# Weighted sum of an attention kernel in two visits per step, and deeper rings for the shifted scores

**Trace summary.** How to read it: one execution, slowest core, us unless ns; L and a number is a source line. 1 busy time by engine, 2 the same in 40 slices (tenths; PEclk the granted TensorE clock), 3 DMA queues, 4 the chain that set the end, 5 groups by cost and what they waited for, 6 DMA issues and landing times.

```text
span 987.0 us, 20513 instructions
## 1 busy us (share of the span) xinstructions
PE 866.8 (88%) x7026; PEld 551.7 (56%) x7026; DVE 724.9 (73%) x1395; ACT 690.5 (70%) x992; POOL 259.2 (26%) x207
## 2 busy tenths in 40 slices
PE   3559999999989899999999899999989989999854
PEld 2315555665656566665666556565656656565533
DVE  4227778878777978878777978787777976788651
ACT  2457777877868787877878687776867786776521
POOL 6524012512143212612124212522130310101012
PEclk9669999999989999999999999998989998999995
DMA  4599999999899989999899989999799998999300
GB/s 129 145 347 361 349 363 308 355 352 338 259 357 331 346 291 300 361 350 339 253 358 356 313 304 296 339 357 317 260 336 310 348 317 247 358 362 315 97 16 15
DMA packets 130429, 292.48 MB, mean 296 GB/s; under 512 B 15754, under 2 KB 35832, under 8 KB 130352
## 3 DMA queue, kind: packets, MB, share of 16 engines
q1 hardware_dynamic: 73776, 150.72, 47.1%
q10 hardware_dynamic: 49152, 130.70, 37.6%
q0 software_dynamic: 7424, 9.97, 3.4%
HBM read 139.12 MB, written 133.58 MB: 276 GB/s over the span
## 4 chain that ended last, share of the span: by engine, by line
PE 57%; DMA 14%; DVE 12%; ACT 7%; issue 7%; POOL 1%; ACTq 1%; SPq 0%; DVEq 0%; POOLq 0%
PE ps_turn L730 17%; DMA s_shifted<-scratch_raw 13%; PE ps_out L745 10%; PE ps_key L718 10%; PE ps_pos L706 8%; DVE s_shifted L1205 8%; PE ps_side L682 2%; PE ps_side L635 2%; ACT s_raw L936 2%; PE ps_side L692 2%; DVE s_shifted L1209 1%; PE ps_side L642 1%; ACT s_probs_t L956 1%; ACT s_hidden L927 1%; ACT L927 1%
## 5 line engine op out<-in xcount | busy, mean ns | idle before, releaser
L1205 DVE CUSTOM_DVE_ANT_0 s_shifted<-ps_key,s_shifted 128x708 f32<-128x708 f32 (+1 forms) x384 | 342.7, 892 | 158.6 <-PE ps_key L718 128.9
L956 ACT ACTIVATE s_probs_t<-ps_turn 118x768 f32<-118x768 f32 (+1 forms) x384 | 292.0, 760 | 116.3 <-PE ps_turn L730 107.6
L936 ACT ACTIVATE s_raw<-ps_pos 128x708 f32<-128x708 f32 (+1 forms) x375 | 285.7, 762 | 76.5 <-PE ps_pos L706 69.7
L730 PE MATMUL ps_turn<-s_ident,s_shifted 128*118 128x128 f32 (+1 forms) x2304 | 308.6, 271 | 12.9 <-ACT s_probs_t L956 10.3
L730 PEld LDWEIGHTS ps_turn<-s_ident,s_shifted 128*118 128x118 f32 (+1 forms) x2304 | 263.2, 140 | 57.2 <-issue 23.2
L1209 DVE TENSOR_SCALAR s_shifted<-s_shifted,s_top 128x708 f32<-128x708 f32 (+1 forms) x384 | 267.3, 696 | 13.7
L718 PE MATMUL ps_key<-s_k_pack,s_q_pack 96*128 96x354 bf16 (+1 forms) x768 | 186.1, 324 | 29.5 <-DVE s_top L1205 28.6
L706 PE MATMUL ps_pos<-s_pos_pack,s_q_pack 99*128 99x354 bf16 (+1 forms) x750 | 184.1, 328 | 20.6 <-ACT s_raw L936 15.6
L745 PE MATMUL ps_out<-s_probs_t,s_v_ones 118*32 118x256 f32 (+1 forms) x2304 | 176.7, 381 | 0.6 <-ACT s_probs_t L956 0.6
L718 PEld LDWEIGHTS ps_key<-s_k_pack,s_q_pack 96*128 96x128 bf16 (+1 forms) x768 | 70.5, 102 | 95.8 <-DVE s_top L1205 53.4
L706 PEld LDWEIGHTS ps_pos<-s_pos_pack,s_q_pack 99*128 99x128 bf16 (+1 forms) x750 | 60.5, 104 | 102.8 <-issue 61.4
(11 more groups left out here) (157 smaller groups left out, 673.4 us busy)
## 6 DMA issues: line engine op xcount, KB each, us to landing
scratch_raw<-s_raw ACTq DMA_DIRECT2D x160, 709.0 KB, 7.6
s_shifted<-scratch_raw SPq DMA_DIRECT2D x80, 1416.0 KB, 10.7
scratch_raw<-s_raw ACTq DMA_DIRECT2D x32, 443.1 KB
s_shifted<-scratch_raw SPq DMA_DIRECT2D x16, 885.0 KB
s_k_pack<-s_parts SPq DMA_DIRECT2D x96, 88.5 KB, 7.2
s_patches<-patches POOLq DMA_DIRECT2D x8, 588.0 KB
s_q_pack<-s_parts SPq DMA_DIRECT2D x96, 48.0 KB, 5.0
s_q_pack<-s_parts SPq DMA_DIRECT2D x96, 40.5 KB, 7.9
```

What stands on the lines that cost most here:

```text
L730: last = pe.transpose(tiles3(ps_turn, ROWS)[0:TP, j // 3, j % 3, 0:rows], shifted[n // GROUP % SHIFT_RING][0:rows, hh, j * TP:(j + 1) * TP ...
L936: act.activation(raw[w % RAW_RING][0:rows, hh, 1:SEQ + 1].rearrange("p (a n) -> p a n", a=2), bank[0:rows, :, 0:HALF], ACT.Copy).then_inc( ...
L956: act.activation(probs_t[m % 2][0:TP, hh, :, at:at + rows].rearrange("p (a b) n -> p a b n", a=2), tiles3(ps_turn, ROWS)[0:TP, :, :, 0:row ...
L1205: dve.tensor_tensor_reduce(out=both, in0=ps_key[0:rows, :, 0:HALF], in1=both, scale=1.0, scalar=-3.0e38, op0=ALU.add, op1=ALU.max, accum_o ...
```

**Old kernel.**

| | before |
|---|---|
| median of 3 runs | 985.36 us (983.16 to 998.33) |
| profiled execution: its time, its span | 988.92 us, 987.0 us |
| PE busy | 866.8 us (88%) |
| VectorE busy | 724.9 us (73%) |
| ScalarE busy | 690.5 us (70%) |
| DMA moved | 292.48 MB, mean 296 GB/s |
| chain that ended last | PE 57%, DMA 14%, DVE 12%, ACT 7%, issue 7% |
| weighted sum, L745 | 2304 matmul instructions, 176.7 us busy |

**Computes.**

```python
content = einsum('bhnd,bhmd->bhnm', q + u_bias, k)
pos_score = einsum('bhnd,mhd->bhnm', q + v_bias, p)
# relative_shift: pad one column in front, read the rows again at a width of one less
padded = pad(pos_score, (1, 0)).reshape(B, H, M + 1, N)
pos_score = padded[:, :, 1:].reshape(B, H, N, M)
attn = softmax((pos_score + content) * scale, axis=-1)
out = einsum('bhnm,bhmd->bhnd', attn, v)
```

**Change tried.** The weighted sum goes by steps: one step's four slots, 128 query columns (68 in the sixth step), in two visits of three chunks each, in the slots with n % 4 = 3 and n % 4 = 1. `probs_t` is halved (two buffers of 128 columns); the space goes to a fourth `shifted` buffer and two more raw pairs. LEAD goes from 18 to 22. ScalarE reads `ps_out` once a step, ahead of the exponential of slots with n % 4 = 2. The slots of one side job (turning the heads) move from 9, 10, 11 to 7, 8, 9. The matmuls stay the same in number of products; in instructions there are twice as many, each on half the columns.

```diff
-LEAD = 18
+LEAD = 22
 LAG = 2
-PV_FROM = 2
-COLS = 2 * ROWS
+VISIT = TILES // 2
-RAW_RING = 4
+RAW_RING = 6
-SHIFT_RING = 3
+SHIFT_RING = 4
-AT_HEADS = (9, 10, 11)
+AT_HEADS = (7, 8, 9)
...
-        probs_t = [sb(f"probs_t{i}", [128, GROUP, TILES, COLS]) for i in range(2)]
+        probs_all = sb("probs_t", [128, 2, GROUP, TILES, ROWS])
+        probs_t = [probs_all[:, i] for i in range(2)]
...
                 last = 2 * (k + (1 if t < STEPS - 1 else 0)) + 1
-                for w in range(last - RAW_RING + 1, last + 1):
+                for w in range(2 * k, last + 1):
                     sp.wait_ge(raw_stored[w % RAW_RING], count(b, 16 * PAIRS_B // RAW_RING, 16 * (w // RAW_RING + 1)))
...
-            def weigh(b, m, j):
+            def weigh(b, k, j0):
+                u, cols_ = k // STEPS, rows_of(k % STEPS)
+                if j0 == 0:
+                    pe.wait_ge(expd, count(b, SLOTS_B, GROUP * (k + 1)))
+                    if (used := count(b, STEPS_B, k)) is not None:
                         pe.wait_ge(out_read, used)
                     pe.wait_ge(v_spread, count(b, UNITS, u + 1))
-                for hh in range(GROUP):
-                    last = pe.matmul(ps_out[hh * VW:(hh + 1) * VW, 0:cols_], v_ones[u % UNITS][:, j, hh, :],
-                                     probs_t[m % 2][0:TP, hh, j, 0:cols_], start=(j == 0), stop=(j == TILES - 1))
+                for j in range(j0, j0 + VISIT):
+                    for hh in range(GROUP):
+                        last = pe.matmul(ps_out[hh * VW:(hh + 1) * VW, 0:cols_], v_ones[u % UNITS][:, j, hh, :],
+                                         probs_t[k % 2][0:TP, hh, j, 0:cols_], start=(j == 0), stop=(j == TILES - 1))
...
             def tail(b, n):
                 if exists(b, n - LAG, SLOTS_B):
                     turn(b, n - LAG)
-                j = n % THIRD - PV_FROM
-                if 0 <= j < TILES and exists(b, n - THIRD, SLOTS_B):
-                    weigh(b, n // THIRD - 1, j)
+                if n % GROUP == 3 and exists(b, n - GROUP, SLOTS_B):
+                    weigh(b, n // GROUP - 1, 0)
+                if n % GROUP == 1 and exists(b, n - 2 * GROUP, SLOTS_B):
+                    weigh(b, n // GROUP - 2, VISIT)
...
             def tail(b, n):
+                if n % GROUP == 2 and exists(b, n - 2 * GROUP - 2, SLOTS_B):
+                    read_out(b, n // GROUP - 2)
                 if exists(b, n - LAG, SLOTS_B):
                     exponentials(b, n - LAG)
-                if n % THIRD == 0 and exists(b, n - 2 * THIRD, SLOTS_B):
-                    read_out(b, n // THIRD - 2)
```

More of the change, by code:

```diff
@@ L128 @@
 STEPS_B = UNITS * STEPS
-THIRD = 2 * GROUP
-THIRDS_U = SLOTS_U // THIRD
-THIRDS_B = UNITS * THIRDS_U
-LEAD = 18
+LEAD = 22
 LAG = 2
-PV_FROM = 2
-COLS = 2 * ROWS
+VISIT = TILES // 2
 PAIR = 2
-RAW_RING = 4
+RAW_RING = 6
 PAIRS_B = SLOTS_B // PAIR
-SHIFT_RING = 3
+SHIFT_RING = 4
 EARLY_EMB, EARLY_TURN, EARLY_SQUARE = 4, 8, 16
@@ L214, in layer @@
         minus_half = sb("minus_half", [TP, TILES])
-        early = probs_t[1][:].rearrange("p h j n -> p (h j n)")
+        early = probs_all[:].rearrange("p i h j n -> p (i h j n)")
         pe_t = early[:, 0:SEQ]
@@ L475, in spread_v @@
                 pool.wait_ge(emptied["v"], reached("v", b, 1))
-                if (used := count(b, THIRDS_B, THIRDS_U * (g - 1))) is not None:
+                if (used := count(b, STEPS_B, STEPS * (g - 1))) is not None:
                     pool.wait_ge(weighed, used)
@@ L648, in turn_heads @@
                 bank = fill("heads", b, c, bank)
-                pe.wait_ge(out_read, count(b, THIRDS_B, THIRDS_B))
+                pe.wait_ge(out_read, count(b, STEPS_B, STEPS_B))
                 for i in range(2):
@@ L733, in turn @@
                 last.then_inc(turned, 1)
-            def weigh(b, m, j):
[L737 to L741, removed]
+            def weigh(b, k, j0):
[3 more added lines that the diff above has]
+                    if (used := count(b, STEPS_B, k)) is not None:
                         pe.wait_ge(out_read, used)
                     pe.wait_ge(v_spread, count(b, UNITS, u + 1))
-                for hh in range(GROUP):
-                    last = pe.matmul(ps_out[hh * VW:(hh + 1) * VW, 0:cols_], v_ones[u % UNITS][:, j, hh, :],
-                                     probs_t[m % 2][0:TP, hh, j, 0:cols_], start=(j == 0), stop=(j == TILES - 1))
-                if j == TILES - 1:
+                for j in range(j0, j0 + VISIT):
+                    for hh in range(GROUP):
+                        last = pe.matmul(ps_out[hh * VW:(hh + 1) * VW, 0:cols_], v_ones[u % UNITS][:, j, hh, :],
+                                         probs_t[k % 2][0:TP, hh, j, 0:cols_], start=(j == 0), stop=(j == TILES - 1))
+                if j0 + VISIT == TILES:
                     last.then_inc(weighed, 1)
@@ L836, in _ @@
             last_b = BATCH - 1
-            for n in range(SLOTS_B, SLOTS_B + THIRD):
+            for n in range(SLOTS_B, SLOTS_B + GROUP + 2):
                 tail(last_b, n)
@@ L948, in exponentials, with read_out @@
             def exponentials(b, n):
-                m, t, hh = n // THIRD, n // GROUP % STEPS, n % GROUP
+                k, t, hh = n // GROUP, n // GROUP % STEPS, n % GROUP
                 rows = rows_of(t)
                 act.wait_ge(turned, count(b, SLOTS_B, n + 1))
-                if n % THIRD == 0:
-                    if (used := count(b, THIRDS_B, m - 1)) is not None:
+                if hh == 0:
+                    if (used := count(b, STEPS_B, k - 1)) is not None:
                         act.wait_ge(weighed, used)
-                at = t % 2 * ROWS
-                act.activation(probs_t[m % 2][0:TP, hh, :, at:at + rows].rearrange("p (a b) n -> p a b n", a=2),
+                act.activation(probs_t[k % 2][0:TP, hh, :, 0:rows].rearrange("p (a b) n -> p a b n", a=2),
                                tiles3(ps_turn, ROWS)[0:TP, :, :, 0:rows], ACT.Exp, scale=SCALE).then_inc(expd, 1)
[L959 to L964, removed]
+            def read_out(b, k):
+                g, t = k // STEPS % UNITS, k % STEPS
+                rows = rows_of(t)
+                act.wait_ge(weighed, count(b, STEPS_B, k + 1))
+                if t == 0:
+                    if (used := count(b, 3, 3 * (k // STEPS_B))) is not None:
                         act.wait_ge(filled["heads"], used)
-                act.activation(out_t[g][:, k * ROWS:k * ROWS + cols_], ps_out[:, 0:cols_],
+                act.activation(out_t[g][:, t * ROWS:t * ROWS + rows], ps_out[:, 0:rows],
                                ACT.Copy).then_inc(out_read, 1)
             def tail(b, n):
+                if n % GROUP == 2 and exists(b, n - 2 * GROUP - 2, SLOTS_B):
+                    read_out(b, n // GROUP - 2)
                 if exists(b, n - LAG, SLOTS_B):
                     exponentials(b, n - LAG)
-                if n % THIRD == 0 and exists(b, n - 2 * THIRD, SLOTS_B):
-                    read_out(b, n // THIRD - 2)
             def side_jobs(b, n):
@@ L1053, in _ @@
             last_b = BATCH - 1
-            for n in range(SLOTS_B, SLOTS_B + THIRD + 1):
+            for n in range(SLOTS_B, SLOTS_B + GROUP + 3):
                 tail(last_b, n)
```

**Predicted.** TensorE was taken to set the pace. From 985 us: weighted sum -12, slots without a visit +12, rings and lead -20, position slots +4, shorter last visits -3, giving 966; stated as 967 us, range 945 to 988.

**Outcome.** The edit cost 2.2% of the run time.

| | before | after |
|---|---|---|
| median, same chip | 984.26 us | 1007.2 us (1005.54 to 1009.53) |
| ratio of the runs, 95% interval | | 1.0223 [1.0183, 1.0263] |
| span of the profiled execution | 987.0 us | 1004.8 us |
| PE busy | 866.8 us | 860.9 us |

The kernel became 2.2% slower; the interval, 1.8 to 2.6%, leaves open whether it is over 2%, not that it is slower. The page of the kernel after first: the weighted sum, the chain that ended last by engine, and VectorE's waits from 90 to 930 us (total us, times, longest us).

A forecast was written before the change was run, and what follows sets the result against it.

The forecast's parts named there:

- TensorE sets the pace: Steady part: TensorE works its slots in order with hardly a gap; VectorE's largest wait, 125.1 us, is for it.
- A visit of three chunks takes 0.78 us: Weighted sum on TensorE: with weight loads hidden, two steps cost 3.1 us instead of 3.4, some 12 us less over the run.
- Slots without a visit wait for the exponential: TensorE's turnings: 1.72 us against about 1.4 of work; four or five more unfilled slots a batch, about 12 us given back.
- Both together cancel: Whole run: about 12 us saved in the weighted sum against about 12 us given back by slots without a visit.
- The rings and the lead are worth 20 us: VectorE's waits for shifted rows: a fourth buffer and four slots more lead should cover them, saving 15 to 25 us.
- the position slots ahead of the loop cost 4: Ahead of the loop: four more position slots cost 3 to 5 us, entered as 4.
- the shorter last visits return 3: Last visits of the weighted sum: being shorter, they return about 3 us.
- The two small terms: Position slots ahead of the loop, costing 4 us, and shorter last visits, returning 3 us.
- The strongest way to slower: TensorE's visits: 24 weight loads don't hide, a visit takes 0.95 us, empty slots all wait; about 1008 us; slower 0.07.

**Why the prediction was wrong.**

The prediction was 967 us, 945 to 988 (its terms add up to 966); the kernel took 1007.2 us against 984.26, ratio 1.0223 [1.0183, 1.0263]. The main cause is none of its terms: ScalarE's loop over the batches stopped staying loaded. The change added a read of the weighted sum for every step and waits, so the loop grew from 285 to 305 instructions, and with more code ahead of it its start moved by 20. Its four jumps back took about 5.2 us each instead of 0.27, with five loads of 8 KB of code in every pass, where there had been none. TensorE stood for 5.2 to 5.5 us each time, and in its next 6.6 us the granted clock was 0.58 to 0.60. Together the four passes between the jumps took 26.4 us more than in the same kernel with its loop moved out of the stall. Three runs show it. The same kernel with the loop put 64 instructions later, and nothing else changed, took 978.64 us, 0.9871 [0.983, 0.9912] of the kernel before; with it 16 later, 1009.06 us, 1.0181 [1.014, 1.0222]; and the kernel before, with nothing but its loop put 40 later, 1010.2 us, 1.0181 [1.0135, 1.0226]. Without the stall the change is worth 0.9 to 1.3%, some 9 to 13 us, where 18 were forecast.

Point by point:

- *"TensorE sets the pace", so the sum may go by its slots.* True inside a batch, but the step that failed lies here: the sum held only what the engines do, and put the fetching of their code at nothing; over ScalarE's four jumps back it cost 26.4 us. The stall reached TensorE within 0.1 us, since the positions' buffer is single: ScalarE's last instruction ended at 519.80 us, TensorE's at 519.91.
- *A visit of three chunks takes 0.78 us.* It did. The chain of waits of the kernel after has them at 0.79 from 480 to 720 us (the first one behind each of the two stalls there, at the lower clock, at 1.44), as in these lines (start us, duration us, work):

```profile
546.43 0.69 PE ps_side L650 x4
...
550.23 0.79 PE ps_out L742 x24
```

- *Slots without a visit wait for the exponential, 1.72 us from turning to turning.* The kernel after, timeline, in a slot without a visit and without a side job: 1.81 us from the first turning to the next.

```profile
422.36 0.82 PE L727 MATMUL ps_turn<-s_ident,s_shifted 128*118 128x128 f32 x6
...
423.21 0.81 ACT L953 ACTIVATE s_probs_t<-ps_turn 118x768 f32<-118x768 f32 x1
...
424.17 0.84 PE L727 MATMUL ps_turn<-s_ident,s_shifted 128*118 128x128 f32 x6
```

- *Both together cancel, 12 us against 12.* The visits alone, with rings and lead as before and the loop out of harm, measured 0.9998 [0.9965, 1.0032]. The net of nothing is shown; the two halves of it were not measured apart.
- *The rings and the lead are worth 20 us, the position slots ahead of the loop cost 4 and the shorter last visits return 3: 19 us.* The mechanism of the rings held: VectorE's waits for shifted rows, 15.5 us before, are gone. The size was too large: with ScalarE's loop moved by 64, 28 and 44 instructions, each without the stall, the change gave 1.3%, 1.1% and 0.9%, some 9 to 13 us, and 13 us against the visits alone on the same chip. The two small terms missed as well. The four more position slots cost nothing ahead of the first batch: VectorE's first key sum starts at 69.4 us with the loop moved by 64, and at 70.8 with the visits alone. The tail did not get shorter: from VectorE's last key sum to the end it takes 41.7 us, and 41.1 in the kernel before. Instead the first batch got longer, which the sum did not have: from VectorE's first key sum of the first batch to that of the second it takes 108.8 us with the deeper rings and the lead of 22, and 103.0 us with the visits alone. In that batch, at 92 to 99 us, ScalarE waits once until it may write `s_parts` again, as six loads out of it are issued behind a load of shifted rows; the kernel before and the visits alone have no such wait (kernel after, ScalarE's waits from 90 to 930 us):

```profile
ACT s_parts L895 <- DMA s_q_pack<-s_parts: 7.4, 1, 7.4
```

- *The strongest way to slower: 24 weight loads in a row don't hide, a visit takes 0.95 us, about 1008 us.* The time was nearly that by coincidence: the visits take 0.79 us, and the loss comes from the jumps back.

The loss could have been suspected from the trace of the kernel before. Its code queue q14 counted 20 packets, and none fell into the 478 us, from 253 to 731, in which ScalarE's loop jumps back; a change that lengthens a loop's code or moves its start puts that at risk. The Trainium skill, "Runtime: NRT & Kernel Launch", section "Instruction fetch mechanics", says that a taken branch whose target lies outside the current window of two 16 KiB blocks (256 instructions each) has to fetch its target before the engine goes on, and that most engines hold 32 KiB of instructions. The trace agrees with the stall: about 5.2 us at each jump. It differs in the size of the pieces: q14's packets are 8 KB, and in the traces of all eight kernels (the one before, the changed one and six in which ScalarE's loop was moved) they come about every 128 of ScalarE's instructions: one at 196 to 202 of its code, one at 321 to 336, one at 449 to 461. Where the eight loops stand fits pieces of 128, of which three stay loaded for the loop; by itself it would fit two blocks of 256 too.

What stays open: which three pieces are held and why not four; the runs show only that a loop over three stayed loaded and one over four did not. Whether the longer loop or the moved start did it was not tried apart; with pieces of 128 as above either would do. That part of the 6.6 us a jump which is not the 5.0 us of the longer jump was read from the clock and not tried by itself.

**What to carry to other kernels.**

Where an engine's work stands in a hardware loop, count its instructions before and after a change and look at the code queue's packets while the loop runs: here none on a pass went with jumps of 0.25 to 0.28 us, and five on each pass with jumps of 4.9 to 5.6. When a change loses time by "issue" waits at the loop's turn, move the loop's start by a few instructions before judging the change itself: here 28 instructions in an idle stretch turned 2.2% slower into 1.1% faster. A stall on an engine that is 70% busy, as ScalarE here, still cost in full (jumps of about 5.2 us left TensorE standing 5.2 to 5.5 us), since a single buffer ties it to the engine that sets the pace.

**What the runs showed of the hardware.**

- In the three kernels whose loop fetched code on every pass a jump back took ScalarE 4.9 to 5.6 us, in the five whose loop fetched none 0.25 to 0.28 us.
- ScalarE's code came in packets of 8 KB, about one every 128 instructions.
- Whether a loop of 285 to 305 instructions stays loaded hung on where it stands: moved by 16 it stalled, by 28 it did not.
- Behind gaps of 5.2 to 5.5 us TensorE's granted clock was 0.58 to 0.60 in its next 6.6 us, and 1.00 in the 5 to 8 us after that; around a jump of the same kernel without the gap it stayed at 1.00.
- 24 loads of 32-column fp32 weights in a row stayed hidden behind matmuls of 128 columns: 0.79 us a visit, where single chunks of 256 columns had taken 0.57.
